# A Mamba block's scan on one core: decays, statistics and a few other instructions move by less than a step

## The chip, the cores and the metric

The kernel runs on one NeuronCore of a Trainium2 chip. Its engines work from instruction lists of their own, in order, and meet only at semaphores: TensorE (PE, matrix products and transposes into PSUM), VectorE (DVE), ScalarE (ACT), GpSimd (POOL) and SyncE (SP), which issues the DMAs. The metric is the device time of one execution in microseconds (us), lower is better. A kernel is built once and executed several times; the median counts.

## The reference

The input is `x` of 16 batches x 512 tokens x 512 channels, all in float32. Per batch:

```
xn      = layernorm(x)                                   # over the 512 channels
u, z    = split(xn @ W_in.T)                             # 2 x 1024 inner channels
u       = silu(causal_conv4(u) + conv_b)                 # four taps per channel
dt,B,C  = split(u @ W_x.T)                               # 32, 16 and 16 wide
delta   = softplus(dt @ W_dt.T + dt_bias)
state   = state * exp(delta*A) + delta*u * B             # scan over the tokens, 16 states per channel
y       = sum_n(state * C) + D * u
s       = ((y * silu(z)) @ H) @ W_out.T                  # H: Hadamard matrix of 1024
g       = silu(xn @ sum_r(factors_r)/sqrt(8) + bias)
out     = x + s * g
```

## The kernel before

The scan sets the shape of the program. The 1024 inner channels of a batch are 8 tiles of 128 partitions; two tiles make a group, so a batch has 4 groups, and a group goes through its 16 states one by one. One state of one group is a **step**: 16 steps per group, 64 per batch (`PERIOD`), 1024 in all. I call a step by its number in the group, from 0 to 15, and the batches and groups from 0 too. In each step, for the two tiles i = 0 and 1:

- ScalarE writes the **decay**, exp(delta * A), into one of three PSUM banks `src` (`decay`, L583). A decay waits until the bank was read, three decays ago, by VectorE's product with C or, in a pooled step, by its scan.
- GpSimd multiplies delta*u by the state's row of B, both tiles at once (`times_b`, `dbu`, L729), two steps ahead of the scan; it has three buffers, so the `dbu` of a step waits for the scans of three steps before.
- VectorE scans over the 512 tokens (`scan`, L809) and multiplies by the row of C (`times_c`, L818). In the five pooled steps of a group (1, 4, 7, 10, 13) the scan goes to `hp` in SBUF and GpSimd does the product with C (L736).
- TensorE transposes the product and adds it up over the states in a PSUM bank `yt` (L384).

Around the steps goes all other work, for the next batches and of the last ones: the layernorm of the batch two ahead (statistics on VectorE L825, L830, L833; the power -1/2 on GpSimd L746; `rs` = -mean/std on VectorE L837; applied on ScalarE L589; turned on TensorE L405 and copied out on ScalarE L596), the x tiles (TensorE L421, tap 0 on ScalarE L630, taps 1 to 3 on VectorE L849, silu L605), the projections (L434, `half` L637, L856), delta for the next group (product L444, then softplus as relu L645, abs L652, exp L656, log L659 on ScalarE and the sum of its two parts on GpSimd L752), D*u (L672, added into `yt` by TensorE at L457), delta*u on GpSimd (L761), z (L480, silu L612), the turned sum's copy out of PSUM (`yts`, L680), its turn back (L498), the product with silu(z) on VectorE (L863), the g branch (L518, silu L618) and the output (L544, L870, L769). Silu needs another table than exp and log, so ScalarE gathers its silus in two **windows** per group, each between two table loads (L710, L713).

The order on each engine is written out by a table of times. `TIMES` runs over all sixteenths of a step (`PARTS` = 16), and each engine's loop issues, at each sixteenth, what is due there; `slot` rounds a time in steps down to sixteenths. The times say nothing of when an instruction runs; they only sort it among its engine's others. Within one sixteenth ScalarE's loop issues decays first, then norms, front and back pieces, then a window. The constants that the change touches are times of this kind:

- `DECAY`: how far ahead of its step a decay is issued: `slot(0.88)` is 14 sixteenths. The first window's time, 5.12, is sixteenth 81 of the group; the decay of step 6, tile 0, is at 96 - 14 = 82.
- `NORM_LOAD`, `NORM_STAT`: times of the four x loads (SyncE, L922) and of their statistics, against the turn of the batch's first x tile, which falls into group 2 of the batch two earlier.
- `x_at`: when TensorE starts an x tile's products; its taps follow by a rule of `taps_at`.
- `XP`: when the projections of a batch begin, in the last step of group 2 of the batch before; they are spaced by 0.27 steps per two tiles.
- `y_back_at`: the two turns of y of a group.
- the sum of delta (L752): 2.2 and 3.85 steps after the tile's product.

Of the kernel before, what the change touches and what calls it, by code (L numbers as in the profile page):

```python
# [14 lines left out]
NS = 16  # L15
# [6 lines left out]
PAIR = 2  # L22
GROUPS = DT // PAIR
PERIOD = GROUPS * NS
# [18 lines left out]
ACC_DVE, ACC_POOL = 2.07, 3.07  # L43


DECAY = 0.88
TIMES_B, TIMES_C = 2.0, 1.38


# [4 lines left out]
def norm_at(b, j):  # L54

    if b == 1:
        return (-74, -73.5, -66, -58)[j] - PERIOD
    return (-96 if b == 0 else 38.75 - 2 * PERIOD) + .56 * j

NORM_LOAD = (-8.5, -8.5, -6.1, -6.15)
NORM_STAT = (-5.62, -5.1, -3.65, -4.0)
NORM_APPLY = (-1.4, -0.3, 0.1, 1.05)


def norm_ahead(b):

    return 11 if b == 1 else 0


def norm_load_at(b, j):
    return -90.5 - PERIOD + .1 * j if b == 1 else norm_at(b, j) + NORM_LOAD[j]


def x_at(b, i):

    if b == 0:
        return -88 + 8 * i
    if b == 1:  # L80
        return (.65, 8.9, 10.7, 16.65, 24.9, 26.7, 32.65, 40.47)[i] - PERIOD
    return (-6 + (i + 1) // 2) * NS + (3.95 if i == 1 else 1.21 if i % 2 else 11.25 if i == 0 else 9.03)


def taps_at(b, i):
# [39 lines left out]
XP = -16.7  # L125


def dt_at(i):

    return (i // PAIR - 1) * NS + (7.7, 8.28)[i % PAIR]  # L130
# [8 lines left out]


def y_back_at(i):
    return (i // PAIR + 1) * NS + (1.45, 3.62)[i % PAIR]


def last_y_back_at(i):
# [11 lines left out]
def slot(time):  # L157

    return int(time * PARTS // 1)
# [38 lines left out]
def program(nc, x, w_in, w_x, w_dt, w_out, a_log, conv_w, chan, factors, bias, consts, bc_dram, out):  # L198
    ctx = ExitStack()
    with ctx:  # L200
# [131 lines left out]
        def ring(b, i):  # L332

            return (b * DT + i) % UG
# [4 lines left out]
        def x_bank(b, i):  # L339
            return (pf, pb, px)[i % 3] if b == 0 else pf  # L340
# [33 lines left out]
        def _(e):  # L374
# [17 lines left out]
            def norm(b, now):  # L392
                for j in range(TT):
                    if now == slot(norm_at(b, j)):
                        e.wait_ge(n_norm.sem, n_norm.upto(b, j + 1))
                        if b == 1 and j == 3:
                            e.wait_ge(n_xnt.sem, n_xnt.upto(b, 1))
                        elif b != 1 and j > 0:
                            e.wait_ge(n_xnt.sem, n_xnt.upto(b, j))
                        elif b == 1:  # L400
                            e.wait_ge(p_hcopy, DT)
                        elif b > 1:
                            e.wait_ge(n_sz.sem, begun["z"])
                        for k in range(KT):
                            mm = e.transpose(turn_bank(b, j)[:, k * P:(k + 1) * P], x_in[j][:, k * P:(k + 1) * P], ident[:, :])  # L405
                        mm.then_inc(n_xturn.sem, 1)

            def front(b, now):
                for i in range(DT):
                    for k in range(KT):  # L410
                        if now == slot(x_at(b, i) + 0.22 * k):
                            if k == 0:
                                if i == 0:
                                    e.wait_ge(n_xnt.sem, n_xnt.upto(b, TT))
                                if b > 0:
                                    e.wait_ge(n_tap.sem, (TAPS - 1) * begun["x"])
                                    e.wait_ge(n_abs.sem, begun["dt"])
                                elif i >= 3:
                                    e.wait_ge(n_tap.sem, n_tap.upto(b, (TAPS - 1) * (i - 2)))
                                e.wait_ge(n_wx[i % 2].sem, n_wx[i % 2].upto(b, i // 2 + 1))  # L420
                            mm = e.matmul(x_bank(b, i)[:, :], w_xt[i % 2][:, k, :], xnt[b % 2][:, k, :],  # L421
                                          start=k == 0, stop=k == KT - 1)
                            if k == KT - 1:
                                mm.then_inc(n_in.sem, 1)
                                begun["x"] += 1
                for i in range(DT):
                    if now == slot(XP + 0.27 * (i // 2)):
                        if i == 0:
                            e.wait_ge(n_sz.sem, begun["z"])
                            e.wait_ge(n_tap.sem, n_tap.upto(b, (TAPS - 1) * DT))  # L430
                        e.wait_ge(n_u.sem, n_u.upto(b, i + 1))

                        h = i % 2 * NX
                        mm = e.matmul(pb[h:h + NX, :], wx_sb[:, i, :], ug[:, ring(b, i), :],  # L434
                                      start=i < 2, stop=i >= DT - 2)
                        if i == DT - 1:
                            mm.then_inc(n_xproj.sem, 1)
                for i in range(DT):
                    if now == slot(dt_at(i)):
                        e.wait_ge(n_tap.sem, (TAPS - 1) * begun["x"])  # L440
                        if i == 0:
                            e.wait_ge(n_xdbl.sem, n_xdbl.upto(b, 1))
                        e.wait_ge(n_abs.sem, begun["dt"])
                        e.matmul(pf[:, :], wdt_sb[0:RANK, i * P:(i + 1) * P], xdbl[0:RANK, :],  # L444
                                 start=True, stop=True).then_inc(n_dt.sem, 1)
                        begun["dt"] += 1
# [123 lines left out]
        def _(e):  # L570
# [122 lines left out]
            for now in TIMES:  # L693
# [5 lines left out]
                for i in range(PAIR):  # L699
                    k, at = divmod(now + slot(DECAY) - 8 * i, PARTS)  # L700
                    if at == 0 and 0 <= k < STEPS:
# [17 lines left out]
        def _(e):  # L719
# [19 lines left out]
            def norm(b, now):  # L739
                if now == slot(norm_at(b, 0) - 2 - norm_ahead(b)):  # L740
                    e.wait_ge(n_stat.sem, n_stat.upto(b, 3 * TT))
                    if b == 0:
                        e.wait_ge(p_power, 1)
                    else:
                        e.wait_ge(n_norm.sem, n_norm.upto(b, 0))
                    e.tensor_tensor(rs[:, :, 0:1], mv[:, :, 1:2], power[:, :, :], ALU.pow).then_inc(n_rstd.sem, 1)  # L746

            def front(b, now):
                for i in range(DT):
                    if now == slot(dt_at(i) + (2.2, 3.85)[i % PAIR]):  # L750
                        e.wait_ge(n_ln.sem, n_ln.upto(b, i + 1))
                        e.tensor_tensor(delta[:, i % 4, :], delta[:, i % 4, :], sp[i % 2][:, :],  # L752
                                        ALU.add).then_inc(n_delta.sem, 1)
# [43 lines left out]
        def _(e):  # L797
# [22 lines left out]
            def norm(b, now):  # L820
                for j in range(TT):
                    first = norm_at(b, 0) + .56 * j + NORM_STAT[j] - norm_ahead(b)
                    if now == slot(first):
# [198 lines left out]
```

## Time and profile before

| | |
|---|---|
| median of 3 runs | 3783.0 us (3777.01 to 3783.03) |
| the profiled execution, its own time | 3778.47 us |
| its span, first to last instruction | 3776.4 us, 45523 instructions |
| VectorE busy | 3617.8 us (96%) |
| GpSimd busy | 3571.0 us (95%) |
| TensorE busy | 3099.1 us (82%), mean granted clock 0.925 |
| ScalarE busy | 2478.8 us (66%) |
| DMA queue of the loads and stores | 666.63 MB, 55.4% of the 16 engines' time |

Busy is the time in which an engine executes something; an engine that waits is not busy. A mean over the span mixes the start, about 95 us before the first scan, with the long middle and the end. The 16 DMA engines have time left, and two engines are near their limit, so the batches have to be looked at one by one.

### The profile page before, as it was taken

The page shows a single profiled execution, that of the slowest core. Times are in us where ns is not written, and L with a number is a line of the kernel's source. Part 1 is how long each engine was busy: PE and PEld are TensorE (multiplying, and loading weights), DVE is VectorE, ACT ScalarE, POOL GpSimd, SP SyncE. Part 2 cuts the span into 40 slices and gives each one's busy share as a digit, 9 for nine tenths or more (in the row PEclk, how much of TensorE's full clock was granted, in tenths as well). Part 3 has the DMA queues.
Part 4 walks back from the last instruction along what each step waited for, and adds up shares of the span by engine and source line. Part 5 has one row for each costly group of instructions (what it writes and reads, how often), then busy time and mean ns, then how long its engine had stood idle before and what let it go on. Part 6 is the DMA issues. An engine that isn't in the chain of part 4 may idle for free.

```text
span 3776.4 us, 45523 instructions
## 1 busy us (share of the span) xinstructions
PE 3099.1 (82%) x13840; PEld 1893.4 (50%) x13840; DVE 3617.8 (96%) x4264; ACT 2478.8 (66%) x3680; POOL 3571.0 (95%) x1708
## 2 busy tenths in 40 slices
PE   6788888888887888888888878878888888888877
PEld 2454555555554555445555445545555555554544
DVE  4889999999999999999999999999999999999998
ACT  4666666666766666666666666666666666666664
POOL 5889999999999999999999999999999999999998
PEclk9888999899999999999999999999999999999988
DMA  5545555555555555555556555555555655555554
GB/s 183 168 147 175 183 170 181 169 189 184 170 188 173 178 187 175 186 178 177 180 185 188 168 183 174 184 188 165 185 183 174 185 176 183 182 177 172 180 172 146
DMA packets 362932, 669.54 MB, mean 177 GB/s; under 512 B 40864, under 2 KB 41248, under 8 KB 361408
## 3 DMA queue, kind: packets, MB, share of 16 engines
q1 hardware_dynamic: 362688, 666.63, 55.4%
q8 instruction: 111, 1.82, 0.2%
q14 instruction: 133, 1.09, 0.1%
HBM read 648.64 MB, written 17.83 MB: 176 GB/s over the span
## 4 chain that ended last, share of the span: by engine, by line
POOL 37%; issue 30%; DVE 18%; PE 7%; ACT 5%; DMA 2%; SPq 0%; POOLq 0%; DVEq 0%; ACTq 0%
POOL dbu L729 22%; POOL hp L736 10%; DVE src L809 7%; DVE hp L809 4%; DVE chd L818 3%; POOL delta L752 3%; DVE ug L849 2%; DMA c_rep<-bc_dram 2%; POOL ug L761 2%; ACT src L583 2%; PE pf L444 1%; PE yt L384 1%; PE px L544 1%; DVE stats L825 1%; PE pb L480 1%
## 5 line engine op out<-in xcount | busy, mean ns | idle before, releaser
L729 POOL TENSOR_TENSOR dbu<-ug,b_rep 128x1024 f32<-128x1024 f32 x1024 | 2404.2, 2364 | 109.6 <-DVE hp L809 90.6
L583 ACT ACTIVATE src<-delta,a_sb 128x512 f32<-128x512 f32 x2048 | 1370.2, 686 | 1057.5 <-DVE chd L818 870.0
L809 DVE TENSOR_TENSOR_SCAN src<-src,dbu 128x512 f32<-128x512 f32 x1408 | 1654.1, 1214 | 66.5 <-ACT src L583 55.4
L384 PEld LDWEIGHTS yt<-ident,chd 128*128 128x128 f32 x5632 | 728.9, 151 | 395.4 <-issue 320.5
L818 DVE TENSOR_TENSOR chd<-src,c_rep 128x512 f32<-128x512 f32 x1408 | 909.7, 678 | 0.2 <-PE yt L384 0.2
L384 PE MATMUL yt<-ident,chd 128*128 128x128 f32 x5632 | 865.2, 290 | 41.5 <-DVE chd L818 41.5
L809 DVE TENSOR_TENSOR_SCAN hp<-src,dbu 128x512 f32<-128x512 f32 x640 | 759.8, 1210 | 23.1 <-ACT src L583 23.1
L736 POOL TENSOR_TENSOR hp<-hp,c_rep 128x1024 f32<-128x1024 f32 x320 | 755.2, 2360 | 0.0
L384 PE MATMUL yt<-ident,hp 128*128 128x128 f32 x2560 | 441.8, 300 | 381.7 <-POOL hp L736 381.5
L384 PEld LDWEIGHTS yt<-ident,hp 128*128 128x128 f32 x2560 | 327.4, 154 | 421.0 <-POOL hp L736 420.1
L544 PE MATMUL px<-wc_sb,ug 128*128 128x512 f32 x976 | 507.3, 623 | 23.2 <-DVE ug L863 23.2
L421 PE MATMUL pf<-xnt,w_xt 128*128 128x512 f32 x984 | 478.6, 613 | 38.8 <-issue 34.0
L480 PE MATMUL pb<-xnt,w_zt 128*128 128x512 f32 x1008 | 469.4, 599 | 4.7 <-ACT sz L612 4.7
L421 PEld LDWEIGHTS pf<-xnt,w_xt 128*128 128x128 f32 x984 | 180.8, 199 | 235.2 <-issue 229.4
L849 DVE SCALAR_TENSOR_TENSOR ug<-pf,cw,ug 128x511 f32<-128x511 f32 x369 | 271.2, 735 | 13.1 <-ACT ug L630 12.0
L480 PEld LDWEIGHTS pb<-xnt,w_zt 128*128 128x128 f32 x1008 | 179.2, 193 | 160.1 <-issue 155.2
L544 PEld LDWEIGHTS px<-wc_sb,ug 128*128 128x128 f32 x976 | 160.7, 195 | 157.9 <-issue 131.3
L518 PE MATMUL px<-f_sb,xnt 128*128 128x512 f32 x512 | 235.5, 592 | 0.0
L752 POOL TENSOR_TENSOR delta<-delta,sp 128x512 f32<-128x512 f32 x128 | 163.0, 1274 | 37.1 <-ACT sp L659 37.1
L444 PE MATMUL pf<-xdbl,wdt_sb 32*128 32x512 f32 x256 | 157.9, 698 | 37.9 <-DVE ug L849 35.0
L710 ACT ACT_TABLE_LOAD x129 | 165.5, 1283 | 2.3
L713 ACT ACT_TABLE_LOAD x129 | 165.5, 1283 | 2.3
(96 smaller groups left out, 2187.6 us busy)
## 6 DMA issues: line engine op xcount, KB each, us to landing
b_rep<-bc_dram SPq DMA_DIRECT2D x1024, 256.0 KB, 3.5
c_rep<-bc_dram SPq DMA_DIRECT2D x1024, 256.0 KB, 3.7
w_xt<-in_w_in SPq DMA_DIRECT2D x128, 256.0 KB, 4.3
w_zt<-in_w_in SPq DMA_DIRECT2D x128, 256.0 KB, 4.3
side<-in_x SPq DMA_DIRECT2D x62, 256.0 KB, 3.8
out<-side SPq DMA_DIRECT2D x62, 256.0 KB, 3.7
sp<-in_x SPq DMA_DIRECT2D x34, 256.0 KB, 4.2
du<-in_x SPq DMA_DIRECT2D x32, 256.0 KB, 4.3
```

What stands on the lines that cost most here:

```text
L384: mm = e.matmul(yt[i][:, j, :], data[:, m % 3, i, j * P:(j + 1) * P], ident[:, :], is_transpose=True, start=False, stop=k % NS == NS - 1 a ...
L421: mm = e.matmul(x_bank(b, i)[:, :], w_xt[i % 2][:, k, :], xnt[b % 2][:, k, :], start=k == 0, stop=k == KT - 1)
L480: mm = e.matmul(z_bank(b, i)[:, :], w_zt[i % 2][:, k, :], xnt[b % 2][:, k, :], start=k == 0, stop=k == KT - 1)
L518: mm = e.matmul(px[:, :], xnt[b % 2][:, k, j * P:(j + 1) * P], f_sb[:, k, :], start=False, stop=k == KT - 1, skip_group_check=True)
L544: mm = e.matmul(out_bank(b, j)[:, :], ug[:, ring(b, i), j * P:(j + 1) * P], wc_sb[:, i, :], start=i == 0, stop=i == DT - 1)
L583: e.activation(src[q % 3][:, :], delta[:, tile % 4, :], ACT.Exp, bias=0.0, scale=a).then_inc(n_decay, 1)
L729: e.tensor_tensor(dbu[:, k % 3, :, :], ug[:, s:s + PAIR, :], b_rep[k % 3][:, None, :].broadcast_to([P, PAIR, TOK]), ALU.mult).then_inc(n_d ...
L736: e.tensor_tensor(hp[:, m % 3, :, :], hp[:, m % 3, :, :], c_rep[k % 4][:, None, :].broadcast_to([P, PAIR, TOK]), ALU.mult).then_inc(n_cp, 1)
L752: e.tensor_tensor(delta[:, i % 4, :], delta[:, i % 4, :], sp[i % 2][:, :], ALU.add).then_inc(n_delta.sem, 1)
L809: e.tensor_tensor_scan(to, src[q % 3][:, :], dbu[:, k % 3, i, :], 0.0, ALU.mult, ALU.add).then_inc(n_scan, 1)
L818: e.tensor_tensor(chd[:, m % 3, i, :], src[q % 3][:, :], c_rep[k % 4][:, :], ALU.mult).then_inc(n_cd, 1)
L849: e.scalar_tensor_tensor(out=ug[:, s, k:TOK], in0=x_bank(b, i)[:, 0:TOK - k], scalar=w, in1=ug[:, s, k:TOK], op0=ALU.mult, op1=ALU.add).th ...
```

## The change

Ten numbers change, and the program's instructions, their sizes and their waits stay. With the table's rule the following places move, in each of the batches that have them:

- Every decay is issued one sixteenth sooner (0.94: 15 sixteenths). It passes what stood in the sixteenth ahead of it: the decay of step 6, tile 0, the first window (the same sixteenth now, and decays go first); those of steps 9 and 10 some softplus pieces; that of step 3, tile 0, the first copy `yts` (L680); in group 3 one passes `half` (L637).
- GpSimd's sum of delta for the first tile of a group goes behind the `dbu` of step 12 instead of ahead of it.
- The statistics of x tiles 0 and 1 come 0.38 steps sooner, those of tile 3 0.25 later; the load of x tile 3 goes behind a load of B (0.5 later).
- The x tile 1 of a batch starts 0.25 later; the first of its four products goes into the middle of a z tile's, and its taps on VectorE go behind the second product with C and behind a scan.
- The last projections go ahead of an accumulation, and the second turn of y is 0.13 later, which changes VectorE's order by one place.

```diff
-DECAY = 0.88
+DECAY = 0.94
...
-NORM_LOAD = (-8.5, -8.5, -6.1, -6.15)
-NORM_STAT = (-5.62, -5.1, -3.65, -4.0)
+NORM_LOAD = (-8.5, -8.5, -6.1, -5.65)
+NORM_STAT = (-6.0, -5.47, -3.65, -3.75)
...
-    return 11 if b == 1 else 0
+    return 11.5 if b == 1 else 0
...
-    return (-6 + (i + 1) // 2) * NS + (3.95 if i == 1 else 1.21 if i % 2 else 11.25 if i == 0 else 9.03)
+    return (-6 + (i + 1) // 2) * NS + (4.2 if i == 1 else 1.21 if i % 2 else 11.25 if i == 0 else 9.03)
...
-    return (i // PAIR + 1) * NS + (1.45, 3.62)[i % PAIR]
+    return (i // PAIR + 1) * NS + (1.45, 3.75)[i % PAIR]
...
-                    if now == slot(XP + 0.27 * (i // 2)):
+                    if now == slot(XP + 0.23 * (i // 2)):
...
-                    if now == slot(dt_at(i) + (2.2, 3.85)[i % PAIR]):
+                    if now == slot(dt_at(i) + (3.2, 3.85)[i % PAIR]):
```

ScalarE, group 0 of a middle batch, from the decays of the first steps to those behind the first window (L710 to L713), before:

```order
L583 ACTIVATE src<-delta,a_sb 128x512 x7
L680 COPY yts<-yt 128x512
L583 ACTIVATE src<-delta,a_sb 128x512
L680 COPY yts<-yt 128x512
L583 ACTIVATE src<-delta,a_sb 128x512 x2
L630 ACTIVATE ug<-pf,ch,cw 128x512
L583 ACTIVATE src<-delta,a_sb 128x512 x3
L710 ACT_TABLE_LOAD
L605 ACTIVATE ug<-ug 128x512
L612 ACTIVATE sz<-pb 128x512
L713 ACT_TABLE_LOAD
L583 ACTIVATE src<-delta,a_sb 128x512 x6
```

The same place on ScalarE with the change:

```order
L583 ACTIVATE src<-delta,a_sb 128x512 x8
L680 COPY yts<-yt 128x512 x2
L583 ACTIVATE src<-delta,a_sb 128x512 x2
L630 ACTIVATE ug<-pf,ch,cw 128x512
L583 ACTIVATE src<-delta,a_sb 128x512 x4
L710 ACT_TABLE_LOAD
L605 ACTIVATE ug<-ug 128x512
L612 ACTIVATE sz<-pb 128x512
L713 ACT_TABLE_LOAD
L583 ACTIVATE src<-delta,a_sb 128x512 x6
```

One decay (step 3, tile 0) has passed the first copy `yts`, and one (step 6, tile 0) the whole window: four stand between tap 0 (L630) and the window instead of three.

ScalarE, group 2, from the last normed x tile (L589) to the decay of step 10: relu, abs, exp and log of the next group's two delta tiles (L645, L652, L656, L659) and copies of the turned x (L596) stand among the decays of step 9 and 10, before:

```order
L589 ACTIVATE du<-du,rs 128x512
L645 ACTIVATE delta<-pf,ch 128x512
L652 ACTIVATE sp<-pf,ch 128x512
L583 ACTIVATE src<-delta,a_sb 128x512
L596 COPY xnt<-pb 128x4x128
L656 ACTIVATE sp<-sp 128x512
L583 ACTIVATE src<-delta,a_sb 128x512
L645 ACTIVATE delta<-pf,ch 128x512
L652 ACTIVATE sp<-pf,ch 128x512
L596 COPY xnt<-pb 128x4x128
L659 ACTIVATE sp<-sp 128x512
L583 ACTIVATE src<-delta,a_sb 128x512
```

And with the change:

```order
L589 ACTIVATE du<-du,rs 128x512
L583 ACTIVATE src<-delta,a_sb 128x512
L645 ACTIVATE delta<-pf,ch 128x512
L652 ACTIVATE sp<-pf,ch 128x512
L596 COPY xnt<-pb 128x4x128
L583 ACTIVATE src<-delta,a_sb 128x512
L656 ACTIVATE sp<-sp 128x512
L645 ACTIVATE delta<-pf,ch 128x512
L652 ACTIVATE sp<-pf,ch 128x512
L596 COPY xnt<-pb 128x4x128
L583 ACTIVATE src<-delta,a_sb 128x512
L659 ACTIVATE sp<-sp 128x512
```

The decay of step 9, tile 0, has passed relu and abs, that of tile 1 the exp, and that of step 10, tile 0, the log.

VectorE, group 2, from the scans of step 4 to those of step 5, with the statistics of x tiles 2 and 3 (L825 sums, L830 mean and variance, L833 adds `EPS`), the product of y with silu(z) (L863) and `rs` (L837); scans are named as the program names the form, before:

```order
L809 SCALAR_TENSOR_TENSOR hp<-src,dbu 128x512
L825 BN_STATS stats<-du 128x6
L830 BN_AGGR mv<-stats 128x2
L809 SCALAR_TENSOR_TENSOR hp<-src,dbu 128x512
L825 BN_STATS stats<-du 128x6
L833 TENSOR_SCALAR mv<-mv 128x1
L830 BN_AGGR mv<-stats 128x2
L833 TENSOR_SCALAR mv<-mv 128x1
L863 TENSOR_TENSOR ug<-px,sz 128x512
L809 SCALAR_TENSOR_TENSOR src<-src,dbu 128x512
L837 SCALAR_TENSOR_TENSOR rs<-mv,rs 128x4
```

And with the change:

```order
L809 SCALAR_TENSOR_TENSOR hp<-src,dbu 128x512
L825 BN_STATS stats<-du 128x6
L830 BN_AGGR mv<-stats 128x2
L809 SCALAR_TENSOR_TENSOR hp<-src,dbu 128x512
L833 TENSOR_SCALAR mv<-mv 128x1
L825 BN_STATS stats<-du 128x6
L830 BN_AGGR mv<-stats 128x2
L863 TENSOR_TENSOR ug<-px,sz 128x512
L833 TENSOR_SCALAR mv<-mv 128x1
L809 SCALAR_TENSOR_TENSOR src<-src,dbu 128x512
L837 SCALAR_TENSOR_TENSOR rs<-mv,rs 128x4
```

The last addition of `EPS`, which GpSimd's power waits for, has gone behind the product with silu(z).

## Rows read from the trace of the kernel before

**Rows 1.** The page's head: the span.

```profile
span 3776.4 us, 45523 instructions
```

**Rows 2.** Stretches: us, busy (x instructions) per engine, clock, DMA; batches 6, 7, end.

```profile
core 0: us, PE busy (x) PEld busy (x) DVE busy (x) ACT busy (x) POOL busy (x), PEclk, DMA share, GB/s
1490.70:1720.20 229.50, 190.39 (x864) 115.87 (x864) 224.76 (x267) 154.13 (x230) 220.69 (x106) 0.94 0.56 179
1720.20:1948.00 227.80, 190.28 (x864) 117.22 (x864) 224.72 (x267) 154.09 (x230) 220.64 (x106) 0.93 0.56 181
3540.00:3756.00 216.00, 164.08 (x764) 110.23 (x764) 203.37 (x226) 128.86 (x188) 215.33 (x101) 0.86 0.53 169
```

**Rows 3.** VectorE's waits, batches 2 to 13: total us, times, longest us.

```profile
DVE src L809 <- ACT src L583: 31.0, 60, 0.8
DVE hp L809 <- ACT src L583: 14.2, 12, 2.2
```

**Rows 4.** Timeline, ScalarE, batch 6, group 0: start, us, instruction, [idle before <- releaser].

```profile
1505.12 0.69 ACT L583 ACTIVATE src<-delta,a_sb 128x512 f32<-128x512 f32 x1 [0.42 <-DVE hp L809]
1505.83 1.28 ACT L710 ACT_TABLE_LOAD   x1
...
1508.28 0.60 ACT L612 ACTIVATE sz<-pb 128x512 f32<-128x512 f32 x1 [0.53 <-PE pb L480]
...
1510.19 1.91 ACT L583 ACTIVATE src<-delta,a_sb 128x512 f32<-128x512 f32 x3
```

**Rows 5.** Timeline, VectorE, batch 6, steps 4 and 6 of group 0, step 6 of group 1.

```profile
1503.86 2.34 DVE L809 TENSOR_TENSOR_SCAN hp<-src,dbu 128x512 f32<-128x512 f32 x2
...
1510.92 2.34 DVE L809 TENSOR_TENSOR_SCAN src<-src,dbu 128x512 f32<-128x512 f32 x2 [0.70 <-ACT src L583]
...
1566.32 2.34 DVE L809 TENSOR_TENSOR_SCAN src<-src,dbu 128x512 f32<-128x512 f32 x2 [0.72 <-ACT src L583]
```

**Rows 6.** Timeline, GpSimd, batch 6, group 0: the first sum of delta.

```profile
1525.74 1.28 POOL L752 TENSOR_TENSOR delta<-delta,sp 128x512 f32<-128x512 f32 x1
```

**Rows 7.** Timeline, VectorE, batch 6, group 2, steps 4 and 5.

```profile
1619.48 0.67 DVE L825 BATCH_NORM_STATS2 stats<-du 128x6 f32<-128x512 f32 x1
...
1620.45 0.15 DVE L833 TENSOR_SCALAR mv<-mv 128x1 f32<-128x1 f32 x1
1620.53 0.69 DVE L863 TENSOR_TENSOR ug<-px,sz 128x512 f32<-128x512 f32 x1
...
1622.27 1.78 DVE L837 SCALAR_TENSOR_TENSOR rs<-mv,rs 128x4 f32<-128x4 f32 x1
```

**Rows 8.** GpSimd's timeline there; all `rs`: ns min/median/max, first and last start.

```profile
1620.69 1.02 POOL L746 TENSOR_TENSOR rs<-mv,power 128x4 f32<-128x4 f32 x1 [0.80 <-DVE mv L833]
1621.68 2.35 POOL L729 TENSOR_TENSOR dbu<-ug,b_rep 128x1024 f32<-128x1024 f32 x1
...
L837 DVE SCALAR_TENSOR_TENSOR rs<-mv,rs x16: 164/1780/1783, 9.5 to 3224.0; 128x4 f32<-128x4 f32 x16
```

**Rows 9.** Timeline, VectorE, group 2: steps 9 and 10 of batch 6, step 10 of 7.

```profile
1637.88 1.23 DVE L809 TENSOR_TENSOR_SCAN src<-src,dbu 128x512 f32<-128x512 f32 x1 [0.46 <-ACT src L583]
...
1644.02 1.22 DVE L809 TENSOR_TENSOR_SCAN hp<-src,dbu 128x512 f32<-128x512 f32 x1 [2.10 <-ACT src L583]
...
1871.83 1.22 DVE L809 TENSOR_TENSOR_SCAN hp<-src,dbu 128x512 f32<-128x512 f32 x1 [0.37 <-ACT src L583]
```

**Rows 10.** Stretches as in rows 2: group 2 of batches 6 and 7, from the second x turn.

```profile
1631.90:1641.00 9.10, 9.10 (x24) 4.22 (x24) 8.25 (x10) 5.38 (x9) 6.84 (x3) 0.62 0.50 174
...
1861.30:1870.40 9.10, 9.06 (x33) 4.70 (x34) 8.14 (x10) 6.84 (x12) 6.80 (x3) 0.81 0.54 180
```

**Rows 11.** Group 2: ScalarE, SyncE's issue; page: x load, KB, us to landing.

```profile
1606.87 0.58 ACT L680 COPY yts<-yt 128x512 f32<-128x512 f32 x1
1608.15 0.69 ACT L583 ACTIVATE src<-delta,a_sb 128x512 f32<-128x512 f32 x1 [0.70 <-DVE hp L809]
...
1611.91 0.43 SPq L922 DMA_DIRECT2D du<-in_x  x1
...
du<-in_x SPq DMA_DIRECT2D x32, 256.0 KB, 4.3
```

More of the change, by code:

```diff
@@ L57, in norm_at @@
         return (-74, -73.5, -66, -58)[j] - PERIOD
-    return (-96 if b == 0 else 38.75 - 2 * PERIOD) + .56 * j
-NORM_LOAD = (-8.5, -8.5, -6.1, -6.15)
-NORM_STAT = (-5.62, -5.1, -3.65, -4.0)
+    return (-96 if b == 0 else 38.75 - 2 * PERIOD) + 0.56 * j
+NORM_LOAD = (-8.5, -8.5, -6.1, -5.65)
+NORM_STAT = (-6.0, -5.47, -3.65, -3.75)
 NORM_APPLY = (-1.4, -0.3, 0.1, 1.05)
 def norm_ahead(b):
-    return 11 if b == 1 else 0
+    return 11.5 if b == 1 else 0
 def norm_load_at(b, j):
```

## The prediction

> **What bounds the kernel now.** I read the stretches first. A middle batch takes 229.5 or 227.8 us, in turn; VectorE is busy for 224.7 us of either, GpSimd for 220.7 and TensorE for 190.4 [rows 2]. So VectorE's own list of instructions is the bound, 98% full, and all that an edit can give back in such a batch is the 3 to 5 us in which VectorE stands still. At the end GpSimd takes over: from 3540 us on it is busy for 215.3 of 216.0 us and VectorE for 203.4 [rows 2]; there an earlier decay is worth nothing. The span is 3776.4 us [rows 1]; the profiled execution took 3778.5.
>
> Next I read VectorE's waits over the twelve batches that are alike (2 to 13, counted from nought). All of them are for one thing, a decay that ScalarE has not written yet: 31.0 us in 60 waits ahead of scans that go to PSUM and 14.2 us in 12 ahead of scans that go to `hp` [rows 3], five and one per batch. They add up to 45.2 us, 3.8 per batch. That is the ceiling of what moving decays can bring here, nearly; a wait costs some 0.09 us more than its idle time, since two scans back to back take 2.34 us and one alone 1.22 or more [rows 5, 9], so that neighbours overlap by about 0.1.
>
> Then I looked at where the six stand, in batch six. Two stand behind the first silu window, in groups 0 and 1, at step 6: 0.70 and 0.72 us [rows 5]. The next stand in group 2, behind the chain of softplus pieces and the copies of the turned x: 0.46 us at step 9 and 2.10 us at step 10, the latter only 0.37 us one batch on [rows 9]. The small rest I leave as it is.
>
> **The change, part by part.**
>
> *The decay ahead of the first window.* What happens now: ScalarE's last decay of step 5 starts at 1505.12, the table load at 1505.83, the silu of z at 1508.28 after a wait of 0.53 for TensorE's z tile, and the first decay of step 6 at 1510.19 [rows 4]. So silu of z could come 1.92 us after the load begins (1508.28 - 0.53 - 1505.83, with the silu of x between), and a decay follows 1.91 us behind it. VectorE's scan waits until 1510.92 and loses 0.70 + 0.09 = 0.79 us [rows 5]. After the change the decay of step 6, tile 0, stands ahead of the load. Its PSUM bank comes free with the second scan of step 4, which ends at 1503.86 + 2.34 = 1506.20 [rows 5]; so it runs from 1506.24 to 1506.93, the load begins at 1506.95, silu of z at 1508.87, when the z tile (there by 1508.28) has come, and the decay of tile 1 runs from 1510.78 to 1511.47. The scan of tile 0 starts on time, at 1510.13, that of tile 1 could at 1511.27 and does at 1511.51: lost 0.24 in place of 0.79. The window is put off by 1.12 us, but half of that was TensorE's wait, and the decay behind it is now the second one. The gain is 0.55 us, or 0.64 if silu of z can overlap its neighbour by the usual 0.09; I take 0.6. Twelve batches with two groups give 24 x 0.6 = 14.4 us. Batches 0, 1 and 14 have the same windows outside the stretch that GpSimd bounds; at the same price they give 3 x 1.2 = 3.6 us. The bounds: nothing, if the z tile comes as much later, and 24 x 0.79 = 19 us.
>
> *Decays ahead of the softplus pieces, group 2.* The decay of step 9, tile 0, no longer stands behind relu and abs, and that of step 10, tile 0, goes ahead of a logarithm. The first ends the 0.46 us wait. The second matters more: it cannot start before relu and abs of the second tile, and that relu waits for TensorE. ScalarE reaches the decay one instruction sooner, 0.69 us as a decay itself takes [rows 4], less the overlap of neighbours: 0.55. What was saved at step 9 only makes the wait at step 10 longer, so 0.55 is the sum for both, 12 x 0.55 = 6.6 us; at least 0, at most the 14.2 us of [rows 3].
>
> *The statistics.* In group 2 the last small addition of `EPS` (L833) now stands behind VectorE's product `ug<-px,sz` (L863), not ahead of it: it was at 1620.45 and the product at 1620.53 [rows 7]. The product takes 0.69 us, some 0.6 of its own, and may start about 0.16 sooner, so the addition comes 0.44 us later. GpSimd's power waits for it already (0.80 us idle before 1620.69), and its `dbu` of step 7 is behind the power [rows 8]. VectorE's `rs` (L837) cannot end before that `dbu`: it lasted from 1622.27 to 1624.05 and the `dbu` to 1624.03 [rows 7, 8], and all but two of the sixteen `rs` are as long (the shortest 164 ns, the median 1780 [rows 8]). So VectorE loses 0.44 us per batch, in 14 batches 6.2 us; from 0 (if the product moves up more than I think) to 0.6 x 14 = 8.4. If 1.78 us were the instruction's own length, a power that ends 0.44 us later, at 1620.69 + 1.02 + 0.44 = 1622.15, would still be ahead of 1622.27 and the loss nought; the sum below would then be 24.6. The Trainium skill has a rule for such a stop ("SBUF — State Buffer", the section "Who interferes with whom"): a VectorE instruction with two SBUF inputs and a GpSimd instruction that reads SBUF shut each other out, and the second one to issue waits for the whole of the first. By it `rs` waits out the `dbu` and the loss is the 6.2 us. The trace agrees: 164 ns is the `rs` that ran with nothing on GpSimd [rows 8].
>
> *GpSimd's first sum of delta one step later.* It takes 1.28 us [rows 6] and changes places with a `dbu`. Nobody waits for the sum soon: what needs it stands behind it on GpSimd itself, the product with delta that follows the second sum. Cost nothing, and a gain of nothing while VectorE is the bound: GpSimd has 229.5 - 220.7 = 8.8 us to spare in a batch [rows 2]. The step 9 and 10 moves make the logarithm later that this sum reads; the sum's new place covers that. If the cover went, the 0.5 us would come out of the 8.8.
>
> *The rest.* The x tile moved by a quarter step keeps its last matmul behind the z tile's, so its end stays; its taps move on VectorE by one scan. The x projections take a place a little sooner. TensorE idles for 39 us of a batch [rows 2], which hides both; without that cover, one short VectorE instruction, 0.7 us a batch [rows 7], 8 us in all. The second turn of y keeps its place on TensorE. The fourth x load moves past a load of b; see the rivals.
>
> The sum: 14.4 + 3.6 + 6.6 - 6.2 = 18.4 us, 3778.5 - 18.4 = 3760.1. The median of the runs shown, 3783.0, stands 4.5 above the profiled time, the lowest 1.5 below. By the median it would be 3765; I say **3761**.
>
> **The rivals.**
>
> *The window takes it back.* If silu of z still waits for TensorE after the move, the decay of tile 1 is late by as much. Against it: the tile was there 0.59 us before the new time, and GpSimd, behind whose product with C (L736) the z tile's products stand on TensorE, has less to do in a batch than VectorE (220.7 against 224.7) and cannot fall far behind it. For it: the margin is small against a window that now begins 1.1 us later. At worst all 18.0 us of the windows go and the two terms of group 2 cancel: 3778 by the profiled time, 3783 by the median, no change. Chance 0.14.
>
> *TensorE's clock decides group 2.* In the stretch from TensorE's stop ahead of the second x turn the granted clock was 0.62 in batch six (both levels, 1.2 and 2.4 GHz, in it) and 0.81 one batch on [rows 10], and VectorE's wait 2.10 and 0.37 us [rows 9]. These take turns now. If after the change it falls the better way each time, six batches gain 1.73 us, 10 us: 3750; if no loss comes at `rs` as well, 3744. Chance 0.16. If always the worse way, 3771, inside the forecast's own range.
>
> *Slower: the x loads come late.* In group 2 the copy L680 of the turned sum, at 1606.87, now stands behind the decay of step 3, which waits for a scan until 1608.15 [rows 11]. The copy then starts at 1608.8, 2 us later; TensorE's turn and the two accumulations of `du` follow it, they free `du`, and SyncE's x loads wait for that. The last one is issued at 1611.91 and lands 4.3 us later in the median [rows 11], at 1616.2; its statistics stand at 1619.48 [rows 7]. With 2 us for the copy and 0.43, one issue [rows 11], for the load of b now ahead of it, it lands at 1618.6, 0.9 before it is wanted. From there each further 0.1 us costs VectorE 0.1 in each of 14 batches, through the power and `rs`. It needs 0.9 us more to begin, and 1.3 on top to eat the 18.4 us; 3.5 us more in all give 3765 + 2.6 x 14 = 3801. For it: the margin shrinks from 3.3 by almost three quarters. Against: the accumulations do not take up all the 2 us, as TensorE is not ready at once. Chance 0.12.
>
> **How the numbers follow.** The forecast (window gain holds, group 2 nets out) has 0.58, with its own range 3748 to 3772. Better clock 0.16, window taken back 0.14, late loads 0.12. From 3740, below the better clock, to 3783, above the window rival, holds all but the late loads and a little: 0.82. A run-to-run difference of 0.2%, 7.6 us, is about what a measurement of this kernel can tell from no change; faster than that takes the forecast and the better clock less a little (0.72), within it the second rival (0.16), beyond it the loads (0.12).
>
> **What would show it.** VectorE's waits ahead of PSUM scans at step 6 of groups 0 and 1 should fall from 0.7 to below 0.3 us and move to the second scan; the two at step 9 of group 2 go; that at step 10 stays, between 0.5 and 2.7; `rs` stays at 1.7 to 1.8 us and starts later against the scan ahead of it; GpSimd's wait ahead of the first sum of delta shrinks. Batches come out near 226 to 228 us. Wrong would be: a wait of 0.5 us or more left at step 6, waits of the statistics for x loads, or VectorE waiting for GpSimd in the middle batches.

## The result, and the profile after

The changed kernel takes 3769.4 us in the median of 19 runs (3753.58 to 3781.83), the kernel before 3783.2 (19 runs): a ratio of 0.9967, 95% interval 0.9958 to 0.9975. It is faster, by 13.8 us where 22 were forecast. The profiled execution took 3767.26 us.

The head, and the stretches of batches 2, 6 and 7 from first scan to first scan; columns as in [rows 2]:

```profile
span 3765.2 us, 45523 instructions
...
569.77:795.67 225.90, 193.55 (x864) 119.68 (x864) 225.16 (x268) 154.05 (x230) 220.84 (x106) 0.92 0.57 182
1481.78:1710.43 228.65, 193.04 (x864) 119.43 (x864) 225.26 (x268) 153.94 (x230) 220.77 (x106) 0.93 0.56 180
1710.43:1939.10 228.67, 193.16 (x864) 119.49 (x864) 225.26 (x268) 153.92 (x230) 220.80 (x106) 0.93 0.56 180
```

Batches 6 and 7 took 229.5 and 227.8 us before [rows 2], 228.65 in the mean. They take 228.65 now: in the long middle nothing was gained. Batches 3 to 13 add up to 2514.5 us before and 2515.0 after. The 11.2 us by which the span is shorter come from batches 1 and 2 (8.0), the start and batch 0 (2.2), batch 14 (1.4) and the end (0.2). VectorE is busy for 0.5 us more per batch, and still has 3.4 us in which it stands still.

VectorE's waits in twelve batches, as in [rows 3]:

```profile
DVE hp L809 <- ACT src L583: 28.8, 11, 2.6
DVE src L809 <- ACT src L583: 3.7, 10, 0.5
DVE stats L825 <- DMA du<-in_x: 1.0, 2, 0.7
```

The 31.0 us in 60 waits are down to 3.7 in 10. But the 14.2 us in 12 have become 28.8 in 11. The places, in batch six. First ScalarE around the first window, then VectorE's scans of step 6 (against [rows 4, 5]):

```profile
1497.25 0.69 ACT L583 ACTIVATE src<-delta,a_sb 128x512 f32<-128x512 f32 x1 [0.42 <-DVE hp L809]
1497.96 1.28 ACT L710 ACT_TABLE_LOAD   x1
...
1499.79 0.59 ACT L612 ACTIVATE sz<-pb 128x512 f32<-128x512 f32 x1
1500.39 1.28 ACT L713 ACT_TABLE_LOAD   x1
1501.69 1.30 ACT L583 ACTIVATE src<-delta,a_sb 128x512 f32<-128x512 f32 x2
```

```profile
1501.15 2.50 DVE L809 TENSOR_TENSOR_SCAN src<-src,dbu 128x512 f32<-128x512 f32 x2
```

The silu of z no longer waits for TensorE, and both scans start behind one another; the pair takes 2.50 us in place of 2.34, which is what is left of the wait, on the second scan.

The statistics in group 2, on VectorE and on GpSimd (against [rows 7, 8]), and all `rs` (ns, shortest, median and longest):

```profile
1609.26 0.68 DVE L825 BATCH_NORM_STATS2 stats<-du 128x6 f32<-128x512 f32 x1
...
1610.07 0.67 DVE L863 TENSOR_TENSOR ug<-px,sz 128x512 f32<-128x512 f32 x1
1610.66 0.14 DVE L833 TENSOR_SCALAR mv<-mv 128x1 f32<-128x1 f32 x1
1610.72 1.22 DVE L809 TENSOR_TENSOR_SCAN src<-src,dbu 128x512 f32<-128x512 f32 x1
1611.94 2.30 DVE L837 SCALAR_TENSOR_TENSOR rs<-mv,rs 128x4 f32<-128x4 f32 x1
```

```profile
1610.88 1.02 POOL L746 TENSOR_TENSOR rs<-mv,power 128x4 f32<-128x4 f32 x1 [1.05 <-DVE mv L833]
1611.88 2.35 POOL L729 TENSOR_TENSOR dbu<-ug,b_rep 128x1024 f32<-128x1024 f32 x1
```

```profile
L837 DVE SCALAR_TENSOR_TENSOR rs<-mv,rs x16: 164/2303/2311, 11.4 to 3212.7; 128x4 f32<-128x4 f32 x16
```

`rs` starts right behind its scan, as before, and ends at 1614.24, with the `dbu` (1614.23); that one runs later against the scan, so `rs` lasts 2.30 us in place of 1.78.

Last the chain of group 2: ScalarE, then VectorE at step 10 (against [rows 9]), then the stretches that start at the second x turn, in batches 2 and 6 (against [rows 10]):

```profile
1631.31 0.69 ACT L645 ACTIVATE delta<-pf,ch 128x512 f32<-128x512 f32 x1 [2.58 <-PE pf L444]
...
1632.93 0.71 ACT L583 ACTIVATE src<-delta,a_sb 128x512 f32<-128x512 f32 x1
```

```profile
1633.67 1.22 DVE L809 TENSOR_TENSOR_SCAN hp<-src,dbu 128x512 f32<-128x512 f32 x1 [2.64 <-ACT src L583]
```

```profile
710.07:719.17 9.10, 9.10 (x41) 5.12 (x42) 9.10 (x12) 8.30 (x15) 6.85 (x3) 1.00 0.55 169
...
1622.09:1631.19 9.10, 9.10 (x24) 4.43 (x24) 8.95 (x11) 5.38 (x9) 6.85 (x3) 0.62 0.47 170
```

In batch 2 the granted clock was 1.00 over the 9.1 us (all at 2.4 GHz), TensorE's records number 41, and VectorE had no wait at step 10. In batch 6 it was 0.62 with 24 records, relu waited 2.58 us for the product with delta's weights and VectorE 2.64. All batches from 3 to 13 are of the second kind.

### The profile page after: what moved, and what is told of

The parts are those of the page before. It is cut to its first block, busy times and chain, and to the rows that moved or that the text cites. A ratio compares the mean times of both kernels' runs of the same rounds, so it can differ in the third digit from the quotient of the medians.

```text
span 3765.2 us, 45523 instructions
## 1 busy us (share of the span) xinstructions
PE 3123.7 (83%) x13840; PEld 1924.9 (51%) x13840; DVE 3626.6 (96%) x4264; ACT 2477.9 (66%) x3680; POOL 3572.0 (95%) x1708
## 4 chain that ended last, share of the span: by engine, by line
POOL 31%; issue 27%; DVE 19%; PE 14%; ACT 6%; DMA 2%; SPq 0%; POOLq 0%; DVEq 0%; ACTq 0%
POOL dbu L729 20%; DVE src L809 8%; POOL hp L736 8%; DVE chd L818 4%; DVE hp L809 4%; PE yt L384 3%; ACT src L583 3%; PE px L544 3%; DVE ug L849 2%; PE pf L421 2%; PE pf L444 2%; PE pb L480 1%; POOL delta L752 1%; POOL ug L761 1%; DMA c_rep<-bc_dram 1%
## 5 line engine op out<-in xcount | busy, mean ns | idle before, releaser
L384 PEld LDWEIGHTS yt<-ident,chd 128*128 128x128 f32 x5632 | 744.9, 153 | 342.9 <-issue 298.1
L384 PE MATMUL yt<-ident,chd 128*128 128x128 f32 x5632 | 877.3, 293 | 18.4 <-DVE chd L818 16.6
L444 PE MATMUL pf<-xdbl,wdt_sb 32*128 32x512 f32 x256 | 160.0, 707 | 28.9 <-DVE ug L849 24.3
L498 PE MATMUL px<-ident,yts 128*128 128x128 f32 x504 | 92.8, 314 | 99.0 <-ACT yts L680 98.0
```

What stands on the lines that cost most here:

```text
L384: mm = e.matmul(yt[i][:, j, :], data[:, m % 3, i, j * P:(j + 1) * P], ident[:, :], is_transpose=True, start=False, stop=k % NS == NS - 1 a ...
```

## The experiments

**Theory A:** what the earlier decays gave was taken back in group 2. TensorE stands still for 3.1 us ahead of the second x turn, and where its clock then falls, the dt products (L444, with delta's weights) come late and VectorE waits at step 10; the new batch fell into that case each time. **Theory B:** the long wait comes from the new order itself. No kernel below changes what is computed; each has its own runs of the kernel before beside it, on the same chip (medians 3780.3 to 3781.6).

**1. TensorE's stop filled, changed kernel.** Three matmuls of zeros add nothing to a bank (the making of the zeros and a wait for them are left out here):

```diff
                     if now == slot(norm_at(b, j)):
+                        if b > 1 and j == 1:
...
+                            for k in range(3):
+                                e.matmul(px[0:64, :], zero[:, :], wc_sb[:, k, :], start=False, stop=False, skip_group_check=True)
                         e.wait_ge(n_norm.sem, n_norm.upto(b, j + 1))
```

> The changed kernel with three more matmuls of zeros, added into the bank of the y product just ahead of the second x turn of each batch, where TensorE stood still for 3.1 us in all twelve middle batches. The result stays as it is. Theory A (the granted clock behind that stop sets the 2.64 us wait of VectorE at step 10 of group 2, and the shorter batch fell into that case in every batch from 3 on): the wait falls below 1 us, the middle batches come from 228.65 to about 226 us, and the time from 3769 to about 3735. Theory B (the wait comes from the new order on ScalarE and VectorE itself): the wait stays at 2 us or more and the time within 0.2% of 3769.

Measured 3739.95 us, ratio 0.9888 (0.9874 to 0.9901). TensorE's rows at the second x turn of batch six, the stretch from it, and VectorE's waits in the middle (line numbers are 2 to 7 higher in kernels with this edit):

```profile
1611.82 2.79 PE L401 MATMUL px<-wc_sb,zero 128*64 128x512 f32 x6
1615.01 0.63 PE L412 MATMUL pb<-ident,sp 128*128 128x128 f32 x4 [0.39 <-ACT xnt L603]
```

```profile
1615.01:1624.11 9.10, 9.10 (x41) 5.13 (x42) 9.10 (x12) 8.30 (x15) 6.85 (x3) 1.00 0.50 172
```

```profile
DVE src L816 <- ACT src L590: 0.8, 2, 0.4
DVE chd L825 <- DVE src L816: 0.7, 2, 0.6
DVE stats L832 <- DMA du<-in_x: 0.4, 1, 0.4
```

The stop is 0.39 us, the clock 1.00, and the wait at step 10 is gone; 1.9 us of scattered waits are left in twelve batches. The turn starts where it did, 140.30 us after the first scan of batch six (140.31 without the zeros), so what changed is the speed behind it. Batches take 225.5 to 226.2 us. As A said, though the time is 5 us above the one it gave.

**2. The same on the kernel before.**

> The kernel before with the same three matmuls of zeros ahead of the second x turn. Theory A: the wait at step 10 is 2.10 us in one batch and 0.37 us in the next; it becomes the small one in all, so batches of 227.8 us in place of 229.5 and 227.8 in turn: six times 1.7 us, from 3783 to about 3773. Theory B: 3783, no difference.

Measured 3760.9 us, 0.9943 (0.9929 to 0.9956): 20.6 us, twice what was expected. VectorE's waits there:

```profile
DVE src L816 <- ACT src L590: 29.2, 36, 1.0
```

All the waits at steps 9 and 10 are gone, and the three at step 6 of groups 0, 1 and 3 are left (0.7 us twice as before, and 1.0 for 0.2 in group 3). So the waits at step 9, and the better batches' 0.37 at step 10, came from the clock as well; the better batches of before were still half slow (0.81 in [rows 10]).

**3. A control: the same matmuls behind the turn**, so that the stop stays:

```diff
                         mm.then_inc(n_xturn.sem, 1)
+                        if b > 1 and j == 1:
...
+                            for k in range(3):
+                                e.matmul(px[0:64, :], zero[:, :], wc_sb[:, k, :], start=False, stop=False, skip_group_check=True)
```

> The changed kernel with the same three matmuls of zeros as in the run that filled TensorE's stop, but issued right behind the second x turn, so that TensorE does the same extra work and still stands still for 3.1 us ahead of the turn. Theory A (the stop, and the granted clock after it, make VectorE's wait at step 10): the wait of 2.6 us and the middle batches of 228.6 us stay, 3765 to 3772. Theory B (any extra work there, or the shifted order, would have helped): as with the filled stop, 225.5 us a batch and 3740.

Measured 3791.6 us, 1.0027 (1.0018 to 1.0037). TensorE in batch six, the stretch from the turn, and VectorE's waits in the middle:

```profile
1636.89 1.09 PE L407 MATMUL pb<-ident,sp 128*128 128x128 f32 x4 [3.10 <-ACT xnt L603]
1637.91 5.20 PE L413 MATMUL px<-wc_sb,zero 128*64 128x512 f32 x6
...
1636.89:1645.99 9.10, 9.10 (x19) 3.19 (x20) 6.66 (x8) 3.31 (x6) 6.84 (x3) 0.68 0.50 172
...
DVE src L816 <- ACT src L590: 36.7, 12, 4.1
DVE hp L816 <- ACT src L590: 11.6, 12, 1.0
```

The same six records that took 2.79 us take 5.20, behind the stop of 3.10. The waits do not go, they grow: 48.3 us in twelve batches, at steps 9 and 10 (4.07 and 0.97 in batch six), and the time is 20 us above the range I gave. Part of that is the added work itself, which stands ahead of the dt products here: in batch 11 the clock was 1.00 behind a stop of 3.11 us, and the two waits were still 1.20 and 0.97. So the run shows that the extra work does not help behind the stop; what the stop alone costs cannot be read from it.

**4. The decays alone** (`DECAY = 0.94` and nothing else).

> The kernel before with the earlier decays alone (0.94 for 0.88). Theory A: the waits at step 6 of groups 0 and 1 and at step 9 of group 2 go as in the changed kernel, `rs` stays at 1.78 us, but the middle batches that are shortened by this fall into the case with the long wait at step 10 again, so 3765 to 3772, about as the changed kernel. By the sum of the prediction, in which the parts simply add: 24.6 us off, 3759. Theory B (the order decides, not the clock): the wait at step 10 is long in all batches and each is the same length.

Measured 3752.55 us, 0.9922 (0.9909 to 0.9936): 29 us off, more than A or the sum gave, and 17 us below the whole change. Two batches in a row, the stretches from their second x turns, and TensorE in each:

```profile
1030.40:1255.38 224.98, 192.09 (x864) 117.91 (x864) 224.69 (x268) 154.08 (x230) 220.56 (x106) 0.93 0.57 183
1255.38:1484.38 229.00, 192.99 (x864) 118.03 (x864) 224.96 (x267) 154.16 (x230) 220.53 (x106) 0.93 0.56 180
...
1170.42:1179.52 9.10, 9.10 (x41) 5.12 (x42) 9.10 (x12) 8.30 (x15) 6.85 (x3) 1.00 0.50 168
1395.37:1404.47 9.10, 9.10 (x22) 4.71 (x22) 8.56 (x11) 5.45 (x9) 6.84 (x3) 0.50 0.50 174
```

```profile
1170.42 0.63 PE L405 MATMUL pb<-ident,sp 128*128 128x128 f32 x4 [3.11 <-ACT xnt L596]
...
1171.84 1.12 PE L444 MATMUL pf<-xdbl,wdt_sb 32*128 32x512 f32 x2
...
1395.37 1.09 PE L405 MATMUL pb<-ident,sp 128*128 128x128 f32 x4 [3.10 <-ACT xnt L596]
...
1398.10 2.07 PE L444 MATMUL pf<-xdbl,wdt_sb 32*128 32x512 f32 x2
```

The stop is 3.1 us in both, the order is the same, and yet the one batch has 2.4 GHz and no wait at all and the other 1.2 GHz and 3.7 us of waits at steps 9 and 10. This settles it against B: the same program, with the same stop, goes either way. Of the middle batches five went the bad way here, and eleven in the changed kernel.

**5. All the rest of the change, without the decays** (`DECAY = 0.88` in the changed kernel).

> The changed kernel with the decays back at 0.88, so all the rest of the change alone. Theory A and the sum of the prediction: the waits of 0.7 us at step 6 are back, `rs` is about 0.5 us longer than before in each batch; 6 to 7 us slower than before by the sum (3790), less if longer batches fall into the better case of the clock (3783). Theory B: the wait at step 10 as before, in turns, since ScalarE's order is the old one.

Measured 3786.1 us, 1.0012 (1.0003 to 1.0021): slower by 4.7. `rs` is 2.31 us long, as expected. Not expected: the wait at step 6 of group 0 is gone here too, without an earlier decay. ScalarE and VectorE there, in batch six; then a `dbu` of GpSimd in group 3, before and here:

```profile
1512.42 0.58 ACT L612 ACTIVATE sz<-pb 128x512 f32<-128x512 f32 x1
...
1514.31 1.91 ACT L583 ACTIVATE src<-delta,a_sb 128x512 f32<-128x512 f32 x3
```

```profile
1515.04 2.35 DVE L809 TENSOR_TENSOR_SCAN src<-src,dbu 128x512 f32<-128x512 f32 x2
```

```profile
1692.87 2.36 POOL L729 TENSOR_TENSOR dbu<-ug,b_rep 128x1024 f32<-128x1024 f32 x1 [1.30 <-DVE hp L809]
...
1697.33 2.35 POOL L729 TENSOR_TENSOR dbu<-ug,b_rep 128x1024 f32<-128x1024 f32 x1 [1.18 <-DVE hp L809]
```

The silu of z finds its tile ready, where it waited 0.53 us before [rows 4]. The way there leads through GpSimd: a tap of the x tile has moved behind the scan that this `dbu` waits for, and the `dbu` starts 28.01 us ahead of batch seven's first scan in place of 27.35. From there GpSimd hardly waits, and what it does comes some 0.7 us sooner: in batch six its product with C starts 9.44 us after the first scan in place of 10.12, and the z tile, behind that product on TensorE, ends at 16.82 in place of 17.50. This is read from the order in the traces; the x tile's edit alone was not run. It is worth 7.7 us of waits (8.5 before, 0.8 here), which the later `rs` eats: batches 2 to 13 add up to 2744.2 us, against 2744.0 before. The 4.7 us lie elsewhere; in the two traces the start and batch 0 take 5.1 us longer here.

**6. The statistics back, the rest of the change kept.**

```diff
-NORM_LOAD = (-8.5, -8.5, -6.1, -5.65)
-NORM_STAT = (-6.0, -5.47, -3.65, -3.75)
+NORM_LOAD = (-8.5, -8.5, -6.1, -6.15)
+NORM_STAT = (-5.62, -5.1, -3.65, -4.0)
```

> The changed kernel with the times of the statistics and of the x loads as before, so that the last addition of the small constant stands ahead of VectorE's product again. By the sum of the prediction: `rs` lasts 1.78 us in place of 2.31 and the time falls by 14 x 0.52 = 7.3 us, to 3762. Theory A: the gain is not simply added; a batch of 225.0 us without waits is that of the decays alone, which took turns between 225.0 and 229.0 us, so about 3752. If the other edits (the x tile, the projections, the sum of delta) matter and not the statistics: 3769.

Measured 3752.2 us, 0.9922 (0.991 to 0.9935): the same as the decays alone. `rs` is at 1.78 us, and batches take 225.1 or 228.9 (one 227.8). So beside the decays it is the statistics and their loads, put back together here, that count: they cost 17.2 us, 7.3 of it by `rs` itself (14 x 0.52). The rest goes with the clock: eleven of the twelve middle batches have the long wait in the changed kernel's trace, five here. That the longer batch falls into the low clock each time is argued from these lengths; what decides it was not tested.

**7. Decays and filled stop, nothing else.**

> The kernel before with the earlier decays and the three matmuls in TensorE's stop, and nothing else. Theory A: no wait at step 10 in any batch, `rs` at 1.78 us, so 225.0 us in every middle batch, 0.5 us below the changed kernel with the same matmuls: 3740 - 14 x 0.5 = 3733. Theory B: as the decays alone, 3752.

Measured 3729.3 us, 0.9861 (0.9847 to 0.9874), every middle batch 225.0 to 225.2. With the clock high in every batch the decays give 31.6 us (against run 2), some 9 of it the waits in group 3 that the zeros had lengthened there. The rest of the change costs 10.7 (run 1 against this one), 7.3 of it by `rs` and 1.4 by a stop of 0.10 us between two taps in each of 13 batches; the other 2 are about the 1.9 us of scattered waits in run 1, none of which stands here.

**8. As run 7, with GpSimd's sum of delta a step later** (`3.2` for `2.2`).

> The kernel before with the earlier decays, the filled stop, and GpSimd's first sum of delta one step later as in the change. The prediction put this at nothing: GpSimd's wait ahead of the sum shrinks, VectorE has no wait in the middle batches, and the time is that of the run without the later sum, 3729, within 2 us. If the later sum delays the product with delta or a `dbu`: waits of VectorE for GpSimd, 0.3 us or more a batch, 3733 or more.

Measured 3728.9 us, 0.9861: no difference, as the prediction had it.

**9. As run 7, with `rs` by four instructions that read one tensor each, the other factor being a scalar per partition** (the counts of their semaphore, left out here, go with it).

```diff
-                    e.scalar_tensor_tensor(out=rs[:, :, 1:2], in0=mv[:, :, 0:1], scalar=-1.0, in1=rs[:, :, 0:1],
-                                           op0=ALU.mult, op1=ALU.mult).then_inc(n_shift.sem, 1)
+                    for j in range(TT):
+                        e.tensor_scalar(rs[:, j, 1:2], mv[:, j, 0:1], rs[:, j, 0:1], -1.0, ALU.mult, ALU.mult).then_inc(n_shift.sem, 1)
```

> As the run before it, and `rs` is made by four instructions of one column each, that read one tensor and take the other factor as a scalar per partition, in place of one that reads two tensors. If `rs` lasts 1.78 us because an instruction with two tensors in SBUF waits there for GpSimd's `dbu`: the four take 0.1 to 0.15 us each, as the addition of the small constant does, and end ahead of the `dbu`; VectorE loses about 0.5 us in place of 1.78, so 1.2 us less in 14 batches, 3733 - 17 = 3716. If the length has to do with the operation or its place, or the scalar is held up in the same way: no change or slower, 3733 or more.

Measured 3719.6 us, 0.9836 (0.9822 to 0.9849), the fastest of all. GpSimd and VectorE there, in batch six:

```profile
1598.28 2.36 POOL L736 TENSOR_TENSOR dbu<-ug,b_rep 128x1024 f32<-128x1024 f32 x1
...
1598.88 0.55 DVE L845 TENSOR_SCALAR rs<-mv,rs 128x1 f32<-128x1 f32 x4
```

The four run in the middle of the `dbu` and take 0.55 us together. So the 1.78 us were the wait for GpSimd and not the operation. The Trainium skill ("SBUF — State Buffer", "Who interferes with whom") states that a VectorE instruction with at most one SBUF input, outside the two-port modes, does not contend with GpSimd; the trace agrees, if the scalars are not counted as a second input (0.55 us beside a running `dbu`). In batch six VectorE's busy time falls by 1.17 us, as expected, but only 0.81 reaches the batch, which takes 224.25 us; 0.36 come back as idle time, 0.18 of it a new wait at step 10.

**10. The changed kernel with filled stop and the four instructions.**

> The changed kernel with TensorE's stop filled and `rs` made by the four instructions of one column. If the later statistics cost VectorE only through the one `rs` that waits out GpSimd's `dbu`, they now cost nothing: the run with the earlier decays alone, filled stop and four instructions took 3720, and this one takes 3720 to 3724 (0.1 us a batch for the x tile's taps on top). If the later addition costs VectorE in another way as well: 0.4 us or more in each of 14 batches, 3726 or more.

Measured 3728.1 us, 0.986 (0.9844 to 0.9877), 8.5 above run 9: the second of the two cases. VectorE is busy for 223.6 us of batch six in both, so the later addition costs VectorE nothing itself. What is added is above all a wait at step 10. The waits for it, and GpSimd's power and TensorE behind it, in this run:

```profile
POOL rs L753 <- DVE mv L840: 14.3, 12, 1.4
...
DVE hp L816 <- ACT src L590: 8.2, 12, 0.7
```

```profile
1598.55 1.02 POOL L753 TENSOR_TENSOR rs<-mv,power 128x4 f32<-128x4 f32 x1 [1.43 <-DVE mv L840]
...
1601.85 2.37 POOL L743 TENSOR_TENSOR hp<-hp,c_rep 128x1024 f32<-128x1024 f32 x1
```

```profile
1604.27 0.66 PE L386 MATMUL yt<-ident,hp 128*128 128x128 f32 x4 [0.80 <-POOL hp L743]
```

In run 9 the same two sums of waits are 8.4 and 2.2 us. So the late addition also goes another way round: GpSimd's power is late (idle 1.43 us in place of 0.66 in batch six, 0.28 of it because the statistics waited for an x load there; 1.2 and 0.7 in the mean of twelve), its `hp` product after it, TensorE's accumulation waits 0.80 us for that, and the second x turn, queued behind it, starts 140.23 us after the batch's first scan in place of 139.68, late for the dt products. In both runs TensorE has no idle time ahead of that turn, so the zeros, which take 2.7 us, now stand in its way themselves; fewer of them were not tried. That this second way was hidden while `rs` held up VectorE is argued, and as the two runs differ by all of the rest of the change, so is the share of the addition in it.

## Why the prediction was right or wrong

- *VectorE is the bound, its waits for decays the ceiling.* Right. With every such wait gone a middle batch takes 225.06 us, 3.6 below the mean of before, where the ceiling was put at 3.8.
- *The first window, 14.4 us.* Right in mechanism and nearly in size. The wait at step 6 of groups 0 and 1 went from 0.7 to nothing ahead of the first scan, and 0.16 is left in the pair, where 0.24 was worked out. The z tile had come. That "the rest", put at nothing, would have ended the wait in group 0 by itself (run 5) was not seen; its gain was only covered by the decays. Batches 0, 1 and 14 became 6.5 us shorter where 3.6 was put, 4.35 of it in batch 1, where the clock behind the stop was 0.50 before and is 1.00 now, so that share is not the window's alone.
- *Decays ahead of the softplus pieces, a gain of 6.6 us.* This is the step that failed. The decay stands one instruction sooner, and the wait at step 9 is gone, but that at step 10 rose to 2.64 us in eleven batches: 28.8 in place of 14.2, 14.6 us lost on that wait, against 10.9 gained at step 9 (11.0 before, 0.1 after); the sum of both is 3.7 us lost, not 6.6 gained. Like for like the move did bring something: in batches with the long wait the two steps cost 2.95 us together before and 2.64 now, 0.31 gained where 0.55 was worked out. What failed is that the sum let the batches take turns as before: six of them had only 1.1 to 1.3 us of these waits, and all six have 2.6 now. The dt product, not ScalarE's order, sets this decay, and its time follows TensorE's clock (runs 1 and 4).
- *The statistics, 6.2 us lost.* Right in mechanism (the `dbu` behind a later power), too small in size: `rs` takes 0.52 us more, 7.3 in 14 batches, and with the loads and the clock 17.2 in all (run 6). The forecast that `rs` keeps its 1.78 us and starts later against its scan was wrong; it starts in the same place and lasts longer. The loss is the same either way.
- *The sum of delta, nothing.* Right (run 8).
- *The small rest, left as it is.* The waits at step 6 of group 3 doubled, 0.19 to 0.43 us in batch six, and the taps of the x tile gained a stop of 0.10 us.
- *The rivals.* The window did not take its gain back. The x loads came closer but hardly late: the last one is issued at 1603.85 in batch six, 122.07 us after the batch's first scan where it was 121.21 (1611.91 - 1490.70, [rows 2, 11]), so 0.9 later and not 2.4, and its statistics waited in two batches of twelve, 1.0 us in all. TensorE's clock did decide group 2, in the worse way in nearly every batch. For that case the prediction gave 3771, and the profiled execution took 3767.3; but it stood as a corner of the forecast, while the better way got a chance of its own. The better way was priced too low as well: with the clock high in every batch the same order takes 3740 (run 1), where 3750 was named, since the better batches of before were still half slow (run 2).
- *The total.* 3769.4 lies in the range; 3761 was 8 us too low. In the traced execution the decays' gain was real, and in batches 3 to 13 the clock and `rs` took all of it back. That it came near is in part luck: how the batches divide between the two ways stood nowhere in the sum, and the runs of the changed kernel differ by 28 us among themselves (3753.6 to 3781.8), those of the kernels with a filled stop by 6 at most. The mean granted clock goes with it, 0.921 in the shortest run and 0.913 in the longest. Fewer bad batches would explain the shorter runs; in the one that was traced eleven of twelve were bad already, so what made others up to 14.6 us longer stays open.

## What to carry to other kernels

When a batch gets shorter, look at each place where TensorE stands still for some microseconds ahead of a chain that another engine waits for: the granted clock behind it, batch by batch, says whether the gain will last. If it alternates, fill the stop with work that adds nothing before tuning the order; here that was worth 21 to 29 us on the same order, nearly as much as the decays at their best, while the same work behind the stop cost 22. And a small VectorE instruction that reads two SBUF tensors is priced by the GpSimd instruction beside it, not by its size.

## What the runs showed of the hardware

- The same stop of 3.1 us, in the same program, left the granted clock at 1.00 in one batch and at 0.50 in the next (run 4). A pair of dt products took 1.12 us at the one and 2.07 at the other.
- In three kernels two batches together take nearly the same time: 457.3 us before (229.5 and 227.8), 457.3 after (228.65 twice) and 457.4 in run 5, though VectorE's waits differ. With the decays alone it is 454.0 (224.98 and 229.00). Whether anything ties the three together is open.
- Of `rs` on four numbers per partition: 164 ns with GpSimd idle, 1.78 or 2.30 us with a `dbu` in flight, 0.55 for four instructions with one tensor each.
